# A vision tower's values, computed from dense token tiles and placed by transfers inside the chip's memory

## What was changed

The values are computed from the five dense token tiles, 128 tokens a matmul, instead of from 64 tokens for each image. ScalarE empties each tile into `v_rows`: the first four lie in pieces 6 and 7 of the gate's `hid` area, the last has a tile of its own. SyncE then copies the rows of each image to its place in `V`, by 20 transfers a group: 16 images, four of which are cut by a tile's edge. Eight of them belong to the first two tiles and count on one semaphore, twelve to the others on a second. The attention products wait for the first semaphore at the first pair and for the second at the fourth pair. VectorE waits for the same semaphores before it writes gate pieces 6 and 14, which lie over the rows. The 27 columns that padded `a1T` are gone, and the order in the head is another.

```diff
@@ -129,14 +129,26 @@
 
 
 def values(g):
-    return [("v", g, i) for i in range(PAIRS // 2)]
+    return each_tile("v", g)
+
+
+def image_parts(t):
+
+    first, n = TILES[t]
+    for b in range(first // SEQ, (first + n - 1) // SEQ + 1):
+        a, e = max(first, b * SEQ), min(first + n, (b + 1) * SEQ)
+        yield b, a - b * SEQ, a - first, e - a
+
+
+VALUE_BATCHES = (range(0, 2), range(2, NT))
+PARTS = [sum(len(list(image_parts(t))) for t in tiles) for tiles in VALUE_BATCHES]
 
 
 def head_jobs():
     return (
         each_tile("embed", 0) + [("a1", 0, 0), ("a1", 0, 1), ("a1", 0, 2), ("qk", 0, 0), ("qk", 0, 1), ("qk", 0, 2), ("a1", 0, 3), ("a1", 0, 4)]
-        + [("qkT", 0, 0), ("qk", 0, 3), ("qkT", 0, 1), ("qk", 0, 4), ("qkT", 0, 2), ("v", 0, 0), ("qkT", 0, 3), ("v", 0, 1), ("qkT", 0, 4),
-           ("v", 0, 2), ("v", 0, 3)]
+        + [("qkT", 0, 0), ("qk", 0, 3), ("qkT", 0, 1), ("qk", 0, 4), ("v", 0, 0), ("qkT", 0, 2), ("v", 0, 1), ("v", 0, 2), ("qkT", 0, 3), ("v", 0, 3),
+           ("v", 0, 4), ("qkT", 0, 4)]
     )
 
 
@@ -358,12 +370,12 @@
 
 
         XC = PATCH * SIDE
-        front = Area("front", 2 * XC + 2 * GRID * P + QK_RING * 2 * D + 2 * 2 * D + DM * (GT + PAST) + PK * D + NT * D + DM * 2 * D + DM * D)
+        front = Area("front", 2 * XC + 2 * GRID * P + QK_RING * 2 * D + 2 * 2 * D + DM * GT + PK * D + NT * D + DM * 2 * D + DM * D)
         xin = front.cut(2 * XC).rearrange("p (b n) -> p b n", b=2)
         xp = front.cut(2 * GRID * P).rearrange("p (u w n) -> p u w n", u=2, w=GRID)
         qk = front.cut(QK_RING * 2 * D).rearrange("p (b n) -> p b n", b=QK_RING)
         swapped = front.cut(2 * 2 * D).rearrange("p (b n) -> p b n", b=2)
-        a1T = front.cut(DM * (GT + PAST)).rearrange("p (k n) -> p k n", k=DM)
+        a1T = front.cut(DM * GT).rearrange("p (k n) -> p k n", k=DM)
         WT = front.cut(PK * D).rearrange("p (k n) -> p k n", k=PK)
         table = front.cut(NT * D).rearrange("p (t n) -> p t n", t=NT)
         wqk_s = front.cut(DM * 2 * D).rearrange("p (k n) -> p k n", k=DM)
@@ -401,6 +413,9 @@
         yT = a2T
         hid_area = sb("hid", [P, FT * GT])
         hidT = hid_area[:].rearrange("p (f n) -> p f n", f=FT)
+
+        v_last = sb("v_last", [P, D])
+        v_rows = [hidT[:, GLU + t % 2, t // 2 * HALF:t // 2 * HALF + D] for t in range(NT - 1)] + [v_last[:]]
         gT = hidT[:, 0:GLU, :]
         patT = hidT[:, 0:PK, :]
         act_area = Area("act_area", 6 * HALF)
@@ -512,6 +527,7 @@
         y_ready = sem("y_ready")
         qk_ready = sem("qk_ready")
         kx_ready = sem("kx_ready")
+        v_in = [sem(f"values_in{h}") for h in range(2)]
         kT_ready = sem("kT_ready")
         exp_ready = sem("exp_ready")
         share_ready = sem("share_ready")
@@ -639,6 +655,15 @@
                 sp.wait_ge(xp_ready, CH + i - 1)
                 load_pixels(g, c)
 
+            def place_values(g):
+
+                for h, tiles in enumerate(VALUE_BATCHES):
+                    for t in tiles:
+                        read_of(sp, "v", g, t)
+                        for b, first, at, n in image_parts(t):
+                            row = PITCH * (b % 2) + first
+                            sp.dma_start(V[row:row + n, b // 2, :], v_rows[t][at:at + n, :]).then_inc(v_in[h], 16)
+
             def store_result(g):
                 all_read(sp, "w2", g, range(NT))
                 store(sp, out, h0[g % 2], g, h2_out)
@@ -648,17 +673,21 @@
                 store(sp, rows, y, g, row_out)
 
             load_next(1, 2)
+            place_values(0)
             load_next(2, 0)
             load_next(2, 1)
             store_result(0)
+            place_values(1)
             load_next(2, 2)
             store_rows(0)
             load_next(3, 0)
             load_next(3, 1)
             store_result(1)
+            place_values(2)
             load_next(3, 2)
             store_rows(1)
             store_result(2)
+            place_values(3)
 
             def load_wi(e):
                 sp.dma_start(ewi[e], exp_wi[e].rearrange("(k p) n -> p k n", p=P)).then_inc(ew_in[e], 16)
@@ -667,7 +696,7 @@
                 sp.dma_start(ewo[e], exp_wo[e].rearrange("(f p) n -> p f n", p=P)).then_inc(ew_in[e], 16)
 
 
-            full_of(sp, "v", LAST, PAIRS // 2 - 1)
+            full_of(sp, "v", LAST, NT - 1)
             all_read(sp, "qkT", LAST, range(NT))
             for e in range(3):
                 load_wi(e)
@@ -751,21 +780,15 @@
                     mm = pe.transpose(bank("qkT", g, t)[:, m * P:m * P + n], qk[0:n, t % QK_RING, m * P:(m + 1) * P], ident[0:n, 0:n])
                 filled(mm, "qkT", g, t)
 
-            def value(g, i):
-
-                vacant_for(pe, "v", g, i)
-                if i == 0:
-                    all_read(pe, "a1", g, range(NT))
-                if g == 0 and i == 0:
+            def value(g, t):
+                a, n = TILES[t]
+                vacant_for(pe, "v", g, t)
+                read_of(pe, "a1", g, t)
+                if g == 0 and t == 0:
                     pe.wait_ge(setup_done, 1)
-                to = bank("v", g, i)
-                for p in range(2):
-                    for k in range(DM):
-                        for j in range(2):
-                            a = (4 * i + 2 * p + j) * SEQ
-                            mm = pe.matmul(to[PITCH * j:PITCH * (j + 1), p * D:(p + 1) * D], a1T[:, k, a:a + PITCH], wv_s[:, k, :],
-                                           start=(k == 0), stop=(k == DM - 1), skip_group_check=True)
-                filled(mm, "v", g, i)
+                for k in range(DM):
+                    mm = pe.matmul(bank("v", g, t)[0:n, 0:D], a1T[:, k, a:a + n], wv_s[:, k, :], start=(k == 0), stop=(k == DM - 1))
+                filled(mm, "v", g, t)
 
             def score(g, i):
                 b = banks.bank("score", g, i)
@@ -801,8 +824,9 @@
             def attend(g, i):
                 pair, j = i // 2, i % 2
                 vacant_for(pe, "out", g, i)
-                if i == 0:
-                    all_read(pe, "v", g, range(PAIRS // 2))
+                if i == 0 or pair * 2 * SEQ < TILES[2][0] <= (pair + 1) * 2 * SEQ and j == 0:
+                    h = min(i, 1)
+                    pe.wait_ge(v_in[h], 16 * PARTS[h] * (g + 1))
                 if j == 0:
                     read_of(pe, "turn", g, 2 * pair)
                     read_of(pe, "turn", g, 2 * pair + 1)
@@ -1038,9 +1062,10 @@
                 act.activation(kT[:, :, a:a + n], src[:, DM:2 * DM, 0:n], ACT.Copy).then_inc(kT_ready, 1)
                 emptied(act.activation(qT[:, :, a:a + n], src[:, 0:DM, 0:n], ACT.Copy, scale=float(HD) ** -0.5), "qkT", g, t)
 
-            def value(g, i):
-                full_of(act, "v", g, i)
-                emptied(act.activation(V[:, 2 * i:2 * i + 2, :].rearrange("p a n -> p (a n)"), bank("v", g, i), ACT.Copy), "v", g, i)
+            def value(g, t):
+                n = TILES[t][1]
+                full_of(act, "v", g, t)
+                emptied(act.activation(v_rows[t][0:n, :], bank("v", g, t)[0:n, 0:D], ACT.Copy), "v", g, t)
 
             def powers(g, s):
                 read_of(act, "score", g, s)
@@ -1249,7 +1274,6 @@
             pool.memset(zero_rows, 0.0).then_inc(const_ready, 1)
             clear_class_columns(0)
             pool.memset(minus_half[:], -0.5)
-            pool.memset(a1T[:, :, GT:], 0.0)
             pool.memset(qT[:, :, GT:], 0.0)
             pool.memset(selcum[:], 0.0)
             pool.memset(v8[:], 1.0)
@@ -1485,6 +1509,8 @@
 
             def hidden(g, i):
                 n, f = i // FT, i % FT
+                if f == GLU:
+                    dve.wait_ge(v_in[n], 16 * PARTS[n] * min(g + 2, GROUPS))
                 read_of(dve, "gate", g, i)
                 dve.scalar_tensor_tensor(hidT[:, f, n * HALF:(n + 1) * HALF], ex[:, i % 3, :], LA, lin[:, i % 3, :], ALU.subtract, ALU.min).then_inc(hid_ready, 1)
 
```

## The computation

```python
def attention(x, wq, wk, wv, wo):
    b, s, _ = x.shape                                   # 64 images, 37 tokens
    q = (x @ wq).reshape(b, s, N_HEADS, HEAD_DIM)
    k = (x @ wk).reshape(b, s, N_HEADS, HEAD_DIM)
    v = (x @ wv).reshape(b, s, N_HEADS, HEAD_DIM)       # the values
    q = apply_rope(q, cos, sin)
    k = apply_rope(k, cos, sin)
    ...                                                 # causal mask, softmax over the 37 keys
    out = jnp.einsum('bhqk,bkhd->bqhd', probs, v).reshape(b, s, -1)
    return out @ wo

h = x + attention(layernorm(x, ln1_g, ln1_b), wq, wk, wv, wo)
out = h + ffn(layernorm(h, ln2_g, ln2_b), w1, w2, w3)   # silu(h w1) * (h w3) @ w2
# then per token: gate_logits = selu(y gate_wi + b) @ gate_wo + b, top 2 of 8 experts
```

## The kernel as it stood

| what | us |
|---|---|
| time, median of 3 runs | 641.96 (641.47 to 642.80) |
| time of the profiled execution | 639.95 |
| its span in the trace | 638.2 |
| TensorE matmuls busy | 567.5 (89%) |
| VectorE busy | 354.8 (56%) |
| ScalarE busy | 226.6 (36%) |
| GpSimd busy | 177.3 (28%) |
| value matmuls (L766), together busy | 29.1 |

### Its profile

The page is one execution under the profiler, slowest core; times in us unless marked ns, Lnnn a source line. Parts: engine busy times, 40 slices in busy tenths (PEclk is TensorE's granted clock), DMA queues, the critical chain, the costliest instruction groups (busy, mean ns, idle before and its releaser), DMA issues. The chain is left out here.

```text
span 638.2 us, 11622 instructions
## 1 busy us (share of the span) xinstructions
PE 567.5 (89%) x4469; PEld 422.4 (66%) x4469; DVE 354.8 (56%) x949; ACT 226.6 (36%) x537; POOL 177.3 (28%) x229
## 2 busy tenths in 40 slices
PE   3299799999999999999999999999999899895680
PEld 2275487776767778767677787767677678684230
DVE  2126676774467753874586556844876655435130
ACT  2103355223266532231485322412845221630130
POOL 5004554413335303222453032032541300000112
PEclk9999979999999999999999999999999999998686
DMA  9480120000100010120100100102900029504100
GB/s 244 97 285 1 39 76 3 1 2 0 39 2 3 1 39 0 54 62 0 39 3 2 39 1 1 40 1 60 374 2 2 2 91 344 170 1 151 39 3 6
DMA packets 23226, 36.95 MB, mean 58 GB/s; under 512 B 2598, under 2 KB 18696, under 8 KB 23167
## 3 DMA queue, kind: packets, MB, share of 16 engines
q1 hardware_dynamic: 20418, 34.19, 17.3%
q10 hardware_dynamic: 1774, 1.49, 0.8%
q0 software_dynamic: 976, 0.47, 0.5%
HBM read 30.99 MB, written 5.59 MB: 57 GB/s over the span
## 5 line engine op out<-in xcount | busy, mean ns | idle before, releaser
L840 PE MATMUL ps<-a2T,glu_area 128*128 128x296 f32 x352 | 89.3, 414 | 2.8 <-ACT a2T L1019 2.8
L840 PEld LDWEIGHTS ps<-a2T,glu_area 128*128 128x128 f32 x352 | 66.3, 190 | 23.0 <-issue 3.1
L863 PE MATMUL ps<-a2T,gate_area 128*128 128x296 f32 x256 | 72.3, 421 | 2.1 <-ACT a2T L1016 1.9
L873 PE MATMUL ps<-gate_area,hid 128*128 128x256 f32 (+1 forms) x320 | 73.1, 383 | 0.0
L1229 POOL TENSOR_TENSOR mix<-mix,share 128x592 f32<-128x592 f32 x32 | 40.2, 1255 | 102.6 <-DVE share L1430 102.6
L873 PEld LDWEIGHTS ps<-gate_area,hid 128*128 128x128 f32 (+1 forms) x320 | 57.1, 182 | 11.5
L733 PE MATMUL ps<-front,hid 128*128 128x256 f32 (+1 forms) x240 | 56.4, 392 | 0.8 <-issue 0.8
L863 PEld LDWEIGHTS ps<-a2T,gate_area 128*128 128x128 f32 x256 | 45.6, 190 | 17.0 <-issue 5.7
L852 PE MATMUL ps<-glu_area,hid 128*128 128x256 f32 (+1 forms) x240 | 54.4, 379 | 0.0
L733 PEld LDWEIGHTS ps<-front,hid 128*128 128x128 f32 (+1 forms) x240 | 44.4, 188 | 11.2 <-issue 2.5
L852 PEld LDWEIGHTS ps<-glu_area,hid 128*128 128x128 f32 (+1 forms) x240 | 43.2, 182 | 11.6 <-issue 4.5
(11 more groups left out here) (187 smaller groups left out, 905.1 us busy)
## 6 DMA issues: line engine op xcount, KB each, us to landing
front<-in_x SPq DMA_DIRECT2D x11, 576.0 KB, 5.2
front<-in_L_ffn_exp_wi SPq DMA_DIRECT2D x3, 1024.0 KB, 9.1
front<-in_L_ffn_exp_wo SPq DMA_DIRECT2D x3, 1024.0 KB, 11.4
mix<-in_L_ffn_exp_wi SPq DMA_DIRECT2D x3, 1024.0 KB, 10.4
mix<-in_L_ffn_exp_wo SPq DMA_DIRECT2D x3, 1024.0 KB, 12.8
glu_area<-in_L_attn_w SPq DMA_DIRECT2D x3, 640.0 KB, 7.1
token_rows<-y SPq DMA_DIRECT2D x3, 528.0 KB, 3.1
gate_area<-in_L_ffn_gate_wi SPq DMA_DIRECT2D x1, 1024.0 KB, 9.5
```

The lines of the kernel that those rows point to most:

```text
L840: mm = pe.matmul(bank(kind, g, i)[:, 0:HALF], w[:, k, :], a2T[:, k, n * HALF:(n + 1) * HALF], start=(k == 0), stop=(k == DM - 1))
L863: mm = pe.matmul(bank("gate", g, i)[:, 0:HALF], gwi_s[:, k, f * P:(f + 1) * P], yT[:, k, n * HALF:(n + 1) * HALF], start=(k == 0), stop=(k ...
L873: mm = pe.matmul(bank("logit", g, t)[0:n, 0:D], hidT[:, f, a:a + n], gwo_s[:, f, :], start=(f == 0), stop=(f == FT - 1))
```

## On the chip

The edit saved 1.3% of the run time.

| kernel | us, median (range, runs) | kernel before beside it | ratio (95% interval) |
|---|---|---|---|
| the change | 632.30 (631.96 to 633.85, 4) | 641.72 (638.27 to 642.80, 4) | 0.9867 (0.9826 to 0.9908) |
| the change, measured again | 633.49 (630.68 to 635.51, 6) | 639.26 (638.26 to 644.38, 11) | 0.9883 (0.9842 to 0.9924) |

The kernel is faster by 1.2 to 1.3%. The profiled execution of the change took 632.07 us, its span is 630.2 us, 8.0 us shorter than before. These are the lines of its page and of its groups of instructions that show what TensorE does: engine, busy us (share), and for the value matmuls line, shapes, count, busy us and mean ns.

What follows compares the result with a forecast made beforehand. TensorE was taken to bound the kernel at the end of a unit. Saving 8.0 us in groups 1 to 3 and 0.7 us in the head, 8.7 us in sum, gave 633.5 us, range 630.5 to 639.0.

Steps and rivals of the forecast that it cites:

- The length of the pass: Value matmuls at a group's end: 20 full-wide records replace 64 half-wide, taking 4.5 us, not 7.15; saves 2.65 us a group.
- All of it lies on the path in groups 1 to 3: Hand-overs of groups 1 to 3: y rows are ready early, so the whole saving shortens the kernel, 8.0 us.
- The head gives 0.7 us: Head group: values run back to back, but score 0 follows the last query transposition and TensorE soon waits 2.85 us; 0.7 us gained.
- The transfers stand off the path: SyncE's 20 transfers a group: up to 0.4 us each, 8 us for all, about 3 us to land, off the path.
- The way to slower: Three later groups: transfers queue behind the 592 KB store, land 5 us late, TensorE starves; 648 us; chance of slower 0.12.

## Afterwards

### Why the prediction was right in its sum and wrong in two of its parts

The forecast was 633.5 us: 8.0 us from groups 1 to 3 and 0.7 us from the head. The kernel got faster, by 9.4 us in one measurement (641.72 to 632.30 us) and 5.8 us in another (639.26 to 633.49 us), and the main cause is TensorE's shorter value pass at the hand-overs of groups 1 to 3, 2.7 to 2.8 us a group. With the value matmuls of three tiles issued twice in these groups, everything else of the change kept, their three stretches grew by 7.96 us and the kernel took 638.45 us, as long as the kernel before it (ratio 1.0004).

**The length of the pass: right.** Twenty records of matmuls, each 0.216 us after the last, were forecast to take 4.5 us; they took 4.48 us in place of 7.15 us. The old pass was long because of its padding, sixteen times 64 tokens for 592. Cut into halves of 64 without padding, two tiles took 1.95 us against 1.89 us at full width.

**All of it lies on the path in groups 1 to 3, 8.0 us: right in mechanism, 0.9 us too much.** The rows of `y` were ready, so TensorE went straight on. From group 1's values to the last `y` the change gained 1.20 + 3.29 + 2.65 = 7.14 us. The missing part is in group 1: behind its hand-over the stretch to group 2's values grew by 1.58 us, while group 2 gave 0.6 us more than its pass. The prediction did not look at the accumulator banks. A fifth value job shifts the ring, the first pixel transposes get a bank that the last attention products have just filled, and TensorE waits 1.34 us for VectorE to empty it. With every later job's old bank put back this wait went, and group 1's stretch fell from 132.30 to 130.39 us; groups 2 and 3 gave 0.67 us of that back.

**The head gives 0.7 us, as TensorE soon waits 2.85 us for VectorE's pixels: wrong, it gave about 2.9 us, and the transfers took that back.** The wait did not swallow the gain: it lasted 2.85 us as before and ended 2.5 us earlier, 12.65 us in place of 15.15 us after the last query projection. With the transfers and the waits for them left out, head and group 0 together took 102.33 us against 105.26 us before. With them they took 105.41 us, and 106.68 us in a second profile. How much of the 2.9 us came from the shorter pass and how much from the head's new order, no run separates; there is one trace of the kernel before.

**The transfers stand off the path, 8 us to issue and 3 us to land: this is the step that failed.** Their price was read from a store of 128 partitions that SyncE issued in 0.4 us. The issue of the twenty took 21.3 us, 1.06 us each, and the bytes of a group, 592 KB, drained at 20 to 25 GB/s for most of the time. The attention products of group 0's fourth pair went on at 100.01 us, 30 us after the first issue, having waited 2.22 us. The prediction looked at the first pair's attention products, which have 15 us and need eight transfers; those that waited are the fourth pair's, which need all twenty. That 37 rows are drained slowly, and not that transfers are many, was shown by cutting each into 32 rows and 5: 37 transfers, the same bytes, no wait, 102.31 us for group 0 and 629.26 us for the kernel. Against the 102.33 us without any transfers, they cost 3.1 and 4.4 us in the two profiles of the change, and 1.4 us where the wait came but the clock stayed at full speed (103.71 us, with the value matmuls issued twice in the later groups).

What stays open in group 0 is the clock. In both profiles of the change TensorE was granted less behind this wait (0.73 and 0.58 of full speed over the 4 us from 100 us on), and the matmuls behind it cost about 1.5 us more in the first (1.46 us for 1.10 us and 3.78 us for 2.87 us among them). Two other executions waited there too, for 2.08 us with the value matmuls issued twice and 1.23 us with the old banks put back, and kept full speed from 90 to 112 us. So the wait is not enough to bring the clock down, and no run settles what else it takes.

**The way to slower did not come.** It was that in the later groups the transfers land 5 us too late, behind a store, so that VectorE holds the gate and TensorE starves. In groups 1 to 3 a whole gate step lies between the values and their use, and VectorE's waits before gate pieces 6 and 14 cost nothing: with the transfers and these waits taken out groups 1 to 3 took 132.15, 130.37 and 105.15 us, within 0.15 us of what they took with them.

That the sum came within 1.2 us of the measured time is in part luck. A head gain put 2.2 us too low and a cost of the transfers put at nothing, 3.1 us, nearly cancelled, and group 1's wait was made up by a start and a tail that were 0.58 and 0.43 us shorter. The start lay between 63.9 and 65.2 us in the traces with dense tiles, against 64.46 us before; the tail lay between 92.6 and 93.2 us in those that can be compared, against 93.50 us, for a reason that no run shows. The kernel before stood at 641.72 us beside the first measurement, and at 639.12 and 639.26 us in the larger samples of 19 and 11 runs; a gain of 5.8 us beside the latter is two thirds of the sum.

### What to carry to other kernels

Price a transfer from a row of its own shape: 592 KB in runs of 37 rows took some 30 us to arrive, where a load of 576 KB landed in 5.2 us in the kernel before (median of 11), and cutting each run into a multiple of 16 rows and a rest took the wait away even at nearly twice the transfers. When a wait is placed in the middle of a stage, work out the slack of every consumer that waits, in the shortest group, not of the first one in a typical group. A change to the number of jobs in a ring of buffers renumbers all that follow: compare who held each buffer before and after.

### What the runs showed of the hardware

- Transfers inside the chip's memory of 37 rows of 1 KB moved at 20 to 25 GB/s, as long as they were not cut; cut into 32 and 5 rows they came in bursts of up to 148 GB/s in the same window (80 to 90 us).
- Two loads of 576 KB that SyncE issued right behind the uncut transfers landed in 10.2 us (median), and in 5.8 us behind the cut ones.
- SyncE's queue took 1.02 us for each of these uncut transfers (17 in 17.38 us), and 0.67 us (32 in 21.57 us) for the cut ones, against 0.39 us for a store of 512 KB.
- Two value matmuls of 64 tokens ran side by side (a start every 0.11 us, from 64 records in 7.15 us), but one of 64 and one of 16 did not: the last tile, so cut, took about 2.1 us against some 1 us at full width.
